# Norm matmuls deferred by one pair, and one output-projection tile moved to the query-block boundary

**Profiler page.** How to read it: one execution, slowest core, us unless ns; L and a number is a source line. 1 busy time by engine, 2 the same in 40 slices (tenths; PEclk the granted TensorE clock), 3 DMA queues, 4 the chain that set the end, 5 groups by cost and what they waited for, 6 DMA issues and landing times.

```text
span 3815.4 us, 38158 instructions; the slowest of 8 cores (3793.7 to 3815.4 us)
## 1 busy us (share of the span) xinstructions
PE 2976.0 (78%) x12322; PEld 937.6 (25%) x12322; DVE 1318.4 (35%) x1826; ACT 2481.6 (65%) x2803; POOL 108.0 (3%) x201
## 2 busy tenths in 40 slices
PE   0178887988988889888888888889888872577675
PEld 0033333222222222222222222222222220222232
DVE  3633333122233232233223232423323233445544
ACT  3421121999888788888888879879888960143433
POOL 1000000000000000000000000000000001000000
PEclk9899999999999899999999999989999985788888
DMA  9511010100000100100100010010110015233241
GB/s 197 161 28 45 23 45 24 24 10 3 27 23 24 39 27 17 34 24 23 43 17 30 17 39 27 21 42 12 32 34 24 17 50 110 52 102 65 65 101 66
DMA packets 138460, 168.20 MB, mean 44 GB/s; under 512 B 77840, under 2 KB 102416, under 8 KB 138272
## 3 DMA queue, kind: packets, MB, share of 16 engines
q1 hardware_dynamic: 110976, 92.31, 9.7%
q0 software_dynamic: 22688, 65.07, 6.3%
q10 hardware_dynamic: 4608, 8.39, 0.6%
HBM read 96.49 MB, written 67.14 MB: 43 GB/s over the span
## 4 chain that ended last, share of the span: by engine, by line
PE 60%; DVE 21%; issue 6%; ACT 4%; SPq 3%; DMA 3%; DVEq 2%; ACTq 1%; POOL 0%; POOLq 0%
PE ps_o L849 24%; PE ps_sc L776 16%; DVE stage L906 10%; PE ps_sc L412 6%; PE ps_w L619 3%; PE ps_sc L456 3%; SPq L1053 3%; DVEq L44 2%; PE ps_bcj L917 2%; PE ps_o L876 2%; PE ps_k L1140 1%; DVE sq_sb L366 1%; DMA wk_sb<-wk 1%; DVE xrT_sb L1084 1%; DVE stage L888 1%
## 5 line engine op out<-in xcount | busy, mean ns | idle before, releaser
L861 ACT ACTIVATE exp_sb<-ps_sc,bias_cols 128x1024 bf16<-128x1024 f32 x2048 | 2085.3, 1165 | 323.3 <-PE ps_sc L776 304.8
L849 PE MATMUL ps_o<-exp_sb,v_sb 128*65 128x512 bf16 x3840 | 1231.7, 403 | 17.9 <-DVE stage L888 17.9
L776 PE MATMUL ps_sc<-qtc_sb,kT_sb 64*128 64x512 bf16 x4096 | 822.0, 391 | 165.0 <-ACT exp_sb L861 65.3
L888 DVE COPY stage<-ps_o 65x512 f32<-65x512 f32 x128 | 82.2, 682 | 1439.5 <-PE ps_o L876 1439.5
L776 PEld LDWEIGHTS ps_sc<-qtc_sb,kT_sb 64*128 64x128 bf16 x4096 | 242.2, 93 | 1092.0 <-issue 1092.0
L849 PEld LDWEIGHTS ps_o<-exp_sb,v_sb 128*65 128x65 bf16 x3840 | 277.4, 112 | 500.5 <-issue 497.2
L906 DVE RECIPROCAL stage<-stage 1x512 f32<-1x512 f32 x112 | 367.1, 3315 | 5.1
L1112 PE MATMUL ps_wo<-wrt_sb,xrT_sb 128*128 128x512 bf16 x512 | 142.2, 442 | 145.4 <-DVE xkT_sb L1093 84.7
L619 PE MATMUL ps_w<-wo_sb,at_sb 128*128 128x512 bf16 x512 | 169.2, 490 | 89.7 <-DVE wo_sb L627 82.0
L424 ACT ACTIVATE qstage<-ps_sc,bqk_sb 128x512 bf16<-128x512 f32 x64 | 44.0, 687 | 264.2 <-PE ps_sc L412 264.2
L1174 PE MATMUL ps_wo<-wvt_sb,kact_sb 128*128 128x512 bf16 x512 | 126.1, 410 | 75.8 <-DVE gg_sb L1204 63.6
(11 more groups left out here) (118 smaller groups left out, 1646.3 us busy)
## 6 DMA issues: line engine op xcount, KB each, us to landing
x_sb<-x SPq DMA_DIRECT2D x64, 512.0 KB, 5.0
x_h<-x1r_sb POOLq DMA_DIRECT2D x32, 512.0 KB, 2.9
x1c_sb<-x_h POOLq DMA_DIRECT2D x8, 2048.0 KB, 17.7
out<-ob_sb SPq DMA_DIRECT2D x8, 2048.0 KB, 10.5
xa_h<-xa_sb ACTq DMA_DIRECT2D x32, 256.0 KB, 5.0
qt_h<-qstage POOLq DMA_DIRECT2D x64, 128.0 KB, 2.2
qtc_sb<-qt_h SPq DMA_DIRECT2D x16, 512.0 KB, 4.8
attn_h<-attnb SPq DMA_DIRECT2D x128, 64.0 KB, 2.2
```

Of the source, the lines that this page charges most:

```text
L776: e.matmul(ps_sc[:, (bp + r2) * 512:(bp + r2 + 1) * 512], kT_sb[lo:lo + 64, pj * S + kt * 128: pj * S + (kt + 1) * 128], qtc_sb[lo:lo + 64 ...
L849: e.matmul(ps_o[r2][0:65, :], v_sb[:, ktg * HW + hh * 65: ktg * HW + hh * 65 + 65], exp_sb[:, eo + r2 * 512: eo + r2 * 512 + 512], start=s ...
L861: e.activation(exp_sb[:, eo:eo + 1024], ps_sc[:, bp * 512:(bp + 2) * 512], AF.Exp, bias=bias_cols[:, pj:pj + 1], scale=0.125),
L888: e.tensor_copy(stage_sb[si][0:65, :], ps_o[r2][0:65, :]), inc=s_aev)
```

**Old kernel.**

| | before |
|---|---|
| timed runs | 3820.87 and 3890.59 us, median 3855.73 us |
| profiled execution, own time | 3816.95 us |
| its span, slowest core (range of eight) | 3815.4 us (3793.7 to 3815.4) |
| granted TensorE clock, mean of a core | 0.913 to 0.929 |
| TensorE matmuls busy | 2976.0 us, 78% |
| ScalarE busy | 2481.6 us, 65% |
| VectorE busy | 1318.4 us, 35% |
| chain that ended last, by engine | PE 60%, DVE 21%, issue 6%, ACT 4% |

**Task.**

```python
# layer norm, 16-head attention (dh = 64) with output projection Wo, layer norm, residual
x = x + _layernorm(attn(_layernorm(x)))
# token-shift mix of x and its predecessor, r = sigmoid(xr Wr'), k = relu(xk Wk')^2
x = x + _layernorm(r * (k @ Wv'))      # applied to _layernorm(x)
...
def attn(x):                           # x already normalised, then gamma, beta
    q, k, v = x @ Wq, x @ Wk, x @ Wv   # split into 16 heads of 64
    scores = einsum('bhqd,bhkd->bhqk', q * scale, k * scale)
    out = einsum('bhqk,bhkd->bhqd', softmax(scores), v)
    return out @ Wo
```

**Modification.** In the projections the norm is taken for two units at a time rather than four, in two banks rather than four. The matmuls and maxima of a pair of units are emitted only after the squares of the pair that follows it (`_norm_flush`), and the squares alternate between the two halves of their buffer. A last flush stands behind the chunks.

In attention, `pending` of a block's last pair is emitted at the end of the block, and the second half of the block's fourth output tile with its statistics right behind it; before, both stood in pair 0 of the next block. The layer-norm pieces are dealt out to the pairs anew.

```diff
-        norm_banks = [ps_w3, ps_bcj, ps_o[0], ps_o[1]]
-        norm_st = {"u": 0, "mm_chk": 0, "red_chk": bvcp, "buf": []}
+        norm_banks = [ps_w3, ps_bcj]
+        norm_st = {"u": 0, "mm_chk": 0, "red_chk": 0, "buf": [], "pend": None}
+
+        def _norm_flush():
+            if norm_st["pend"] is None:
+                return
+            buf, sl, sq_done = norm_st["pend"]
+            norm_st["pend"] = None
+            ph.wait("tensor", s_v, sq_done)
+            if norm_st["red_chk"]:
+                ph.wait("tensor", s_v, norm_st["red_chk"])
+            for j2 in range(2):
+                ph.op("tensor", lambda e, j2=j2, sl=sl:
+                      e.matmul(norm_banks[j2][0:1, 0:512], ones128b[:],
+                               sq4_sb[:, (sl + j2) * 512:(sl + j2 + 1) * 512],
+                               start=True, stop=True),
+                      inc=(s_t if j2 == 1 else None))
+            norm_st["mm_chk"] = s_t.n
+            ph.wait("vector", s_t, norm_st["mm_chk"])
+            for j2, (idx, dst) in enumerate(buf):
+                ph.op("vector", lambda e, j2=j2, idx=idx:
+                      e.reduce_max(qm_sb[0:1, idx:idx + 1],
+                                   norm_banks[j2][0:1, 0:512], axis=AX.X),
+                      inc=(s_v if j2 == 1 else None))
+            norm_st["red_chk"] = s_v.n
 
         def emit_norm(idx_qm, dst_ap):
             norm_st["buf"].append((idx_qm, dst_ap))
             norm_st["u"] += 1
-            if norm_st["u"] % 4 == 0:
+            if norm_st["u"] % 2 == 0:
+                g = norm_st["u"] // 2 - 1
+                sl = (g % 2) * 2
                 _fs, _fc = pj_uses[-1]
                 ph.wait("vector", _fs, _fc)
                 if norm_st["mm_chk"]:
                     ph.wait("vector", s_t, norm_st["mm_chk"])
...
                 sq_done = s_v.n
...
+                _norm_flush()
+                norm_st["pend"] = (norm_st["buf"], sl, sq_done)
                 norm_st["buf"] = []
...
+        _norm_flush()
         ph.drain("vector")
...
                                 if pj == 0:
                                     if qc >= 2:
-                                        for _ec in range(1, EC):
-                                            p3a_T_ec(e3, _ec)
-                                        p3a_Av(e3)
+                                        p3a_As(e3)
+                                        p3a_Bv(e3)
                                     p3a_loads(qc - 1)
                                 elif pj == 1:
                                     if qc >= 2:
-                                        p3a_As(e3)
-                                        p3a_Bv(e3)
-                                    p3a_stepT(t0)
-                                elif pj == 2:
-                                    if qc >= 2:
                                         p3a_Bs(e3)
                                         p3a_C(e3)
+                                    p3a_stepT(t0)
+                                elif pj in (2, 4, 6):
+                                    k = pj // 2 - 1
+                                    p3a_As(t0 + k)
+                                    p3a_Bv(t0 + k)
                                 elif pj in (3, 5, 7):
                                     k = (pj - 3) // 2
-                                    p3a_As(t0 + k)
-                                    p3a_Bv(t0 + k)
-                                elif pj in (4, 6):
-                                    k = pj // 2 - 2
                                     p3a_Bs(t0 + k)
                                     p3a_C(t0 + k)
-                                    p3a_stepT(t0 + k + 1)
+                                    if k < 2:
+                                        p3a_stepT(t0 + k + 1)
...
             if qc >= 1:
                 t3b = 4 * (qc - 1) + 3
-                if NP >= 8:
-                    p3a_Bs(t3b - 1)
-                    p3a_C(t3b - 1)
                 p3a_x3load(t3b)
                 p3a_T_ec(t3b, 0)
             if tail_mm2[0] is not None:
                 tail_mm2[0]()
                 tail_mm2[0] = None
+            if pending[0] is not None:
+                pending[0]()
+                pending[0] = None
+            if qc >= 1:
+                for _ec in range(1, EC):
+                    p3a_T_ec(t3b, _ec)
+                p3a_Av(t3b)
```

More of the change, by code:

```diff
@@ L364, in emit_norm @@
                 for j2, (idx, dst) in enumerate(norm_st["buf"]):
-                    ph.op("vector", lambda e, j2=j2, dst=dst:
-                          e.tensor_mul(sq4_sb[:, j2 * 512:(j2 + 1) * 512], dst, dst),
-                          inc=(s_v if j2 == 3 else None))
+                    ph.op("vector", lambda e, j2=j2, dst=dst, sl=sl:
+                          e.tensor_mul(sq4_sb[:, (sl + j2) * 512:(sl + j2 + 1) * 512],
+                                       dst, dst),
+                          inc=(s_v if j2 == 1 else None))
                 sq_done = s_v.n
[L369 to L385, removed]
+                _norm_flush()
+                norm_st["pend"] = (norm_st["buf"], sl, sq_done)
                 norm_st["buf"] = []
@@ L958, in build_nc @@
         if QC >= 2:
[L959 to L962, removed]
+            p3a_As(4 * (QC - 2) + 3)
+            p3a_Bv(4 * (QC - 2) + 3)
         p3a_loads(QC - 1)
         if QC >= 2:
[L965 to L968, removed]
+            p3a_Bs(4 * (QC - 2) + 3)
+            p3a_C(4 * (QC - 2) + 3)
         for ti in range(4 * (QC - 1), NTI):
```

**After the run.** Change in run time: -2.6%.

The kernel after takes 3713.58 us (median, 3703.79 to 3800.73) where the kernel before, timed beside it, takes 3822.98 us (3811.37 to 3922.05): a ratio of 0.9735, 95% interval 0.9703 to 0.9768, faster by 2.65%. (Executions in which one die ran at a lower granted clock stand in the ranges and medians and are left out of the ratios.) Timed a second time the ratio was 0.9698 (0.9666 to 0.9729). The forecast was 3741 us in a range of 3712 to 3795 us.

The account below looks back on a forecast made before the run. The prediction took TensorE to set the pace in the projections, idle while VectorE squared, and attention's boundary loss and pair 0's gain to nearly cancel. Sum: 3820 - 84 + 5 = 3741 us, range 3712 to 3795 us.

Parts of the forecast that it names:

- The stalls that go: Projections: about 31 TensorE stalls of 2.7 us before norm matmuls, waiting for VectorE's squares, go; 84 us less some residue.
- the first wait: Projections: about 27 us of TensorE's idle time, put down to VectorE's late start, which the change doesn't cure.
- VectorE kept up with two banks: Projections: two squares and two maxima of 0.67 us fit in 3.8 us of matmuls, so two banks suffice.
- The boundary between query blocks: Attention: next exponential 6.3 us later, pair 0's 6.83 us starvation gone, seven times; cancelling within 2 us per boundary.
- Block 0: Attention: the block without a moved tile pays about 1 us more.
- 5 us of cost in all: Attention: allowance for the whole cost of the moved work at the block boundaries, 5 us.
- The sum: Whole kernel: 3820 less 84 for stalls plus 5 of cost gives 3741 us.

**Why the prediction was right in the main and too small by a quarter.**

**The main cause.** The change is faster because TensorE no longer stands still for VectorE's squares in the projections. Its idle time before the norm matmuls, which sum these squares, fell from 113.8 us to 29.2 us, the projections ended 96 us earlier (mean of eight cores, 669.1 to 573.0), and with the deferred norms alone the kernel took 3720.35 us, a ratio of 0.9746, where the whole change has 0.9735 in one timing and 0.9698 in another. Deferral is what counts, not the size of the group: with the same pairs and banks but each pair's matmuls right behind its own squares, the idle time was 159.1 us and the kernel was 1.8% slower than before (ratio 1.0178).

**The stalls that go (forecast 84 us).** Right: 113.8 less 29.2 is 84.6. That the first wait would stay, at about 27 us, was right as well; the trace after has one wait left, of 29.2 us. VectorE kept up with two banks, as forecast from two squares and two maxima of 0.67 us against 3.8 us of matmuls.

**What the forecast left out: the clock.** The projections ended 96 us earlier, 12 more than the stalls. In the kernel before the granted clock from 230 to 500 us was 0.96, a mean of stretches at its upper level (2.4 GHz) and short ones at its lower (1.2 GHz) amid the stalls; after, it was 1.00. Without the waits the projections took 388.1 us before and 375.3 after, and TensorE's busy time at the lower clock came to 39.4 and 7.0 us. With the same pairs not deferred, 64 waits that come to 159.1 us, the clock was 0.92, and 45 us were lost beyond the waits themselves (420.4 against 375.3), with 89.6 us at the lower clock. The forecast counted a stall by its length alone. The Trainium skill, in "TensorE: Matmul & The Clock Gate" (section "HAM oscillation — how this bites in real kernels"), describes a kernel whose TensorE waits between bursts, falls back to the lower clock again and again, and pays for that beside the waits. This case's traces agree in kind: 0.92, 0.96 and 1.00 with 159.1, 113.8 and 29.2 us of waiting. The single waits here, mostly 2.0 to 2.8 us, are shorter than the ones in that kernel.

**The boundary between query blocks (forecast: 6.3 us lost there, 6.8 us back in pair 0, the first pair of heads of the next block).** Right in mechanism, sizes a little short on both sides: the boundary pair grew from 41.3 to 49.6 us, pair 0 shrank from 41.3 to 33.4 us. On one core the gap between exponentials there went from 6.09 to 13.61 us. The forecast counted seven of each; six lie inside attention, which changes nothing since they cancel. Block 0, which moves no tile, paid 2.6 us (281.5 to 284.1, mean of eight cores) where 1 us was forecast. Over attention these places together cost 5.1 us (49.4 and 2.7 lost, 47.0 back), so the 5 us that were forecast were right for the places that the forecast had read.

**The step that failed: "5 us of cost in all".** Attention became 20 us shorter in the profiled executions, and with the attention half of the change alone the kernel took 3795.69 us, a ratio of 0.9945. The forecast read only the boundary and pair 0, and put everything else in attention at nothing. The gain is in pair 1, the second pair of heads of a block: 44.2 to 39.5 us in blocks 2 to 6 and as much in block 7, 28.5 us in all. There, before, the residual and statistics of the moved tile stood on VectorE ahead of the copy that empties the next tile's one PSUM bank; on one core TensorE waited 2.94 us for that copy, ran both halves of the tile at half rate, and ScalarE got no scores for 11.05 us. After, those pieces are done one pair earlier, the wait is 1.34 us, the halves run at full rate, and ScalarE waits 6.14 us. With the broadcast and the half tile still at the boundary, but the layer-norm pieces dealt to the pairs as before, pair 1 took 44.3 us again and attention 2463.6 us, 36 more than after the whole change (2427.2) and 16 more than before it (2447.4): the move to the boundary pays only through the new dealing. Of pair 1's 4.7 us, 3.2 are the copy, which starts that much earlier, and 1.4 the second half of the tile, which took 3.40 us at a granted clock of 0.54 before and 1.99 us at 0.97 after (means of 48). Why the clock is low there was not tested; it goes with the longer wait, 3.15 us against 1.31.

**The sum.** About 84 of stalls, 12 with the clock and 20 in attention make 116 us, 4 of which the last stage lost in that execution; forecast were 84 less 5, 79 us. That the time, 3713.58 us, fell inside the range is in part luck: it is 1.6 us above the low end, both terms that the forecast lacked work in one direction, and the second timing, 3708.62 us, lies below the range.

**What to carry to other kernels.**

Let an engine that needs another engine's answer run on with work it already has, and fetch the answer one group later: two more units of work between squares and matmuls hid every wait but the first, with half the banks. A stall of TensorE is priced by its length and by the clock that it brings down: here 130 us of added waits, in pieces of about 2 us, made the projections 175 us longer. Before pricing a moved piece, look at what stands ahead of the copy that frees a single bank, on the copying engine, in every place that the new order touches.

**What the runs showed of the hardware beyond that.**

Short waits were enough to bring the granted clock down: with waits of 1.97 to 2.02 us between bursts of sixteen matmuls the same burst took 3.62 us or, after some of the waits, 5.31 and 4.96 us. And in pair 1 both halves of an output tile, eight matmuls each, were slow in the kernel before (3.44 us for the second) and fast in the kernel after (1.89 us), at granted clocks of 0.53 and 1.00, so that the same work in the middle of attention had nearly twice the price. With the layer-norm pieces dealt as before, the first half mostly ran fast (2.12 us in the mean) and the second, behind a wait of 4.26 us, did not (3.45 us).
